# First stage of a four-layer block: fp32 offset convolution on row tiles, hat products in PSUM, bias products moved, stores in pieces, two read queues

### What is the reference?

```python
x = x + _L0_conv_ref(_ln_c(x), ...)          # LayerNorm over channels first
# inside:
v = jnp.einsum('oc,nchw->nohw', Wv, x)
offsets = _conv2d(x, off_w, off_b)           # 3x3, padding 1
aw = jax.nn.sigmoid(_conv2d(x, attn_w, attn_b))
...                                          # xp, yp: the grid plus the offsets
sampled = corner(y0, x0, wy0 * wx0) + corner(y0, x1, wy0 * wx1) + corner(y1, x0, wy1 * wx0) + corner(y1, x1, wy1 * wx1)
head_out = jnp.einsum('nhckxy,nhkxy->nhcxy', sampled, awr)
combined = head_out.reshape(N, OUT, Ho, Wo_sp)
return jnp.einsum('oc,nchw->nohw', Wo, combined)
```

### Which lines change?

- Convolution: weights and inputs stay fp32 in one copy each; the image halves are two row tiles of 64 rows, each with a product of its own per tap, taken in turn. The split of the weights and the subtractions for the low parts are gone. The padded input's first block is copied by ScalarE, the second by VectorE.
- The 16 bias products come after the convolution instead of inside the first LayerNorm; their weights have a buffer of their own.
- The convolution result is stored per chunk in two pieces, one for each block.
- The row hat times the attention weight is written to a PSUM tensor `YW` (banks 3 to 5) and read from there by the hat products.
- The sampled sums are stored in partition order and read back by sixteen transfers, eight issued by SyncE and eight by ScalarE; the output product of a block waits for its own eight.

```diff
+        PSA = ctx.enter_context(nc.psum_tensor("psall", [P, 8 * BLK], F32))
+        PS = [PSA[:, i * BLK:(i + 1) * BLK] for i in range(8)]
...
+        def comb_rows(hf, n):
+            return half(XC, hf)[:, n * HPIX:(n + 1) * HPIX]
+
+        def acc_rows(hf, n):
+            return dram(acc_d, (hf * 8 + n) * HD * HPIX, [[16 * HD * HPIX, HEADS], [HPIX, HD], [1, HPIX]])
...
             for ch in range(2):
-                sp.wait_ge(S["co_done"], 4 * (ch + 1))
-                sp.dma_start(conv_d[ch * CCH:(ch + 1) * CCH, :], CO[:, ch, :]).then_inc(S["co_stored"], 16)
-                sp.wait_ge(S["co_stored"], 16 * (ch + 1))
+                for b in range(NB):
+                    sp.wait_ge(S["co_done"], 4 * ch + 2 * (b + 1))
+                    sp.dma_start(conv_d[ch * CCH:(ch + 1) * CCH, :].rearrange("c (h x) -> c h x", h=HALVES)[:, :, b * BLK:(b + 1) * BLK],
+                                 CO[:, ch, :].rearrange("c (h x) -> c h x", h=HALVES)[:, :, b * BLK:(b + 1) * BLK]).then_inc(
+                                     S["co_stored"], 16)
+                sp.wait_ge(S["co_stored"], 32 * (ch + 1))
...
-            for hf in range(HALVES):
-                sp.dma_start(half(XC, hf).rearrange("p (n x) -> p n x", x=HPIX),
-                             dram(acc_d, hf * C * COLS, [[HPIX, C], [C * HPIX, 8], [1, HPIX]])).then_inc(S["comb_loaded"], 16)
+            for n in range(8):
+                sp.dma_start(comb_rows(0, n), acc_rows(0, n)).then_inc(S[f"comb_loaded{n // 4}"], 16)
...
+            act.wait_ge(S["acc_stored"], 16)
+            for n in range(8):
+                act.dma_start(comb_rows(1, n), acc_rows(1, n)).then_inc(S[f"comb_loaded{n // 4}"], 16)
...
-                if i == 0:
-
-                    pe.wait_ge(S["l1w_loaded"], 32)
-                    for n in range(E * HCH):
-                        mm = nc.tensor.matmul(PS[5][:, n:n + 1], L1W[:, n * P:(n + 1) * P], LN1[0:C, n // HCH:n // HCH + 1], start=True, stop=True)
-                    mm.then_inc(S["lnb_ready"], 1)
...
-            pe.wait_ge(S["zp_ready"], 4)
-            pe.wait_ge(S["conv_w_ready"], 2)
-            for g in range(8):
-                chunk, hf, b = g // 4, g // 2 % 2, g % 2
-                if g >= 4:
-                    pe.wait_ge(S["co_done"], g - 3)
+            pe.wait_ge(S["conv_w_loaded"], 16)
+            for g in range(0, 8, 2):
+                chunk, b = g // 4, g // 2 % 2
+                if chunk == 0:
+                    pe.wait_ge(S["zp_ready"], b + 1)
+                else:
+                    pe.wait_ge(S["co_done"], g - 2)
                 for tap in range(TAPS):
-                    zv = ZP[hf][:].rearrange("c (n y x) -> c n y x", n=HIMG, y=P18)
-                    win = zv[:, 2 * b:2 * b + 2, tap // 3:tap // 3 + H, tap % 3:tap % 3 + W]
-                    for part, cw in enumerate((CWH, CWL)):
+                    for hf in range(HALVES):
+                        win = half(ZP, hf).rearrange("c (n y x) -> c n y x", n=HIMG, y=P18)[
+                            :, 2 * b:2 * b + 2, tap // 3:tap // 3 + H, tap % 3:tap % 3 + W]
                         o = (tap * 2 + chunk) * CCH
-                        mm = nc.tensor.matmul(PS[g % 4][0:CCH, :], cw[:, o:o + CCH], win, start=(tap == 0 and part == 0),
-                                              stop=(tap == TAPS - 1 and part == 1))
-                mm.then_inc(S["conv_ready"], 1)
+                        mm = nc.tensor.matmul(PS[(g + hf) % 4][0:CCH, :], half(CW, hf)[:, o:o + CCH], win, start=(tap == 0),
+                                              stop=(tap == TAPS - 1))
+                        if tap == TAPS - 1:
+                            mm.then_inc(S["conv_ready"], 1)
+            pe.wait_ge(S["l1w_loaded"], 32)
+            for n in range(E * HCH):
+                mm = nc.tensor.matmul(PS[5][:, n:n + 1], L1W[:, n * P:(n + 1) * P], LN1[0:C, n // HCH:n // HCH + 1], start=True, stop=True)
+            mm.then_inc(S["lnb_ready"], 1)
...
-            pe.wait_ge(S["comb_loaded"], 32)
             for b in range(NB):
+                pe.wait_ge(S[f"comb_loaded{b}"], 128)
                 nc.tensor.matmul(PS[b][:], BD[:, P:2 * P], blk(XC, b), start=True, stop=True).then_inc(S["mix_ready"], 1)
...
+            YW = PSA[:, 3 * BLK:3 * BLK + TAPS * HPIX]
+
             def weight(n):
 
                 ny, nx = SHIFTS[n]
                 if nx == 0:
                     dve.wait_ge(S["hat_ready"], 2 if ny == 0 else 2 + len(DISP) + ny)
-                    ch.link(dve.tensor_tensor(HYS[:, ny, :], HYS[:, ny, :], aw, ALU.mult))
+                    if n:
+                        dve.wait_ge(S["prd_ready"], n)
+                    ch.link(dve.tensor_tensor(YW, HYS[:, ny, :], aw, ALU.mult))
                 if ny == 0:
                     dve.wait_ge(S["hat_ready"], 3 + nx)
                 if n >= 3:
                     dve.wait_ge(S["amp_ready"], n - 2)
-                dve.tensor_tensor(PRD[n % 3], HYS[:, ny, :], HXS[:, nx, :], ALU.mult).then_inc(S["prd_ready"], 1)
+                dve.tensor_tensor(PRD[n % 3], YW, HXS[:, nx, :], ALU.mult).then_inc(S["prd_ready"], 1)
```

More of the change, by code:

```diff
@@ L161, in sem @@
             return ctx.enter_context(nc.semaphore(name))
-        PS = [ctx.enter_context(nc.psum_tensor(f"ps{i}", [P, BLK], F32)) for i in range(8)]
+        PSA = ctx.enter_context(nc.psum_tensor("psall", [P, 8 * BLK], F32))
+        PS = [PSA[:, i * BLK:(i + 1) * BLK] for i in range(8)]
         X = sb("X", [P, COLS])
@@ L211, in program @@
         GAIN = sb("GAIN", [P, 2])
-        CWH = sb("CWH", [P, TAPS * CONV_OUT], F32R)
-        CWL = sb("CWL", [P, TAPS * CONV_OUT], F32R)
+        CW = sb("CW", [P, TAPS * CONV_OUT])
+        L1W = sb("L1W", [C, E * HID])
         CB = sb("CB", [CCH, 2])
-        ZP = [sb(f"ZP{hf}", [P, HIMG * P18 * P18], F32R) for hf in range(HALVES)]
+        ZP = sb("ZP", [P, HIMG * P18 * P18])
         FAR = sb("FAR", [P, 2])
@@ L246, in program @@
         assert arena_at[0] <= 20300, arena_at
-        L1W = ARENA[0:C, TAPS * CONV_OUT:TAPS * CONV_OUT + E * HID]
         MW = ARENA[:, TAPS * CONV_OUT + E * HID:TAPS * CONV_OUT + E * HID + MW_COLS]
@@ L371, in program @@
             far_in far_ready far_known vimg_loaded gen_step
-            gain_ready lnb_ready l1w_loaded exp_all x_loaded const_loaded route_loaded mix_loaded conv_w_loaded setup_done conv_w_ready
+            gain_ready lnb_ready l1w_loaded exp_all x_loaded const_loaded route_loaded mix_loaded conv_w_loaded setup_done
             ln_centred ln_xc ln_sq ln_var ln_veps var2_ready dev2_ready ln_rstd ln_rb ln_bc z_ready x_ready
-            zp_hi zp_ready conv_ready co_done v_ready vpad_done co_stored off_loaded vpad_stored win_loaded
-            hat_ready prd_ready amp_ready smp_ready smp_used psmp_ready psmp_used samp_done acc_stored comb_loaded mix_ready
+            zp_ready conv_ready co_done v_ready vpad_done co_stored off_loaded vpad_stored win_loaded
+            hat_ready prd_ready amp_ready smp_ready smp_used psmp_ready psmp_used samp_done acc_stored comb_loaded0 comb_loaded1 mix_ready
             logits_ready exp_in exp_done gate_ready wt_ready wts_ready
@@ L387, in program @@
         w_d = nc.dram_tensor("w_rows", (E, P, WT_COLS), F32).ap()
-        acc_d = nc.dram_tensor("acc_scratch", (C, N_IMG * PIX), F32).ap()
+        acc_d = nc.dram_tensor("acc_scratch", (P, HD * HPIX), F32).ap()
         def dram(t, off, ap):
@@ L406, in img, with zp_in @@
             return blk(t, b).rearrange("c (n y x) -> c n y x", n=2, y=H)
-        def zp_in(hf, b, part):
-            v = half(ZP[hf], part).rearrange("c (n y x) -> c n y x", n=HIMG, y=P18)
+        def zp_in(b):
+            v = ZP.rearrange("c (n y x) -> c n y x", n=HIMG, y=P18)
             return v[:, 2 * b:2 * b + 2, 1:1 + H, 1:1 + W]
+        def comb_rows(hf, n):
+            return half(XC, hf)[:, n * HPIX:(n + 1) * HPIX]
+        def acc_rows(hf, n):
+            return dram(acc_d, (hf * 8 + n) * HD * HPIX, [[16 * HD * HPIX, HEADS], [HPIX, HD], [1, HPIX]])
         block = ctx.enter_context(nc.Block())
@@ L421, in _ @@
             sp.dma_start(CST[:], d["cst"][:, 0:int(C_END)]).then_inc(S["const_loaded"], 16)
-            sp.dma_start(ARENA[:, 0:TAPS * CONV_OUT], d["conv_w"]).then_inc(S["conv_w_loaded"], 16)
+            sp.dma_start(CW[:], d["conv_w"]).then_inc(S["conv_w_loaded"], 16)
             for t, n in ((BD, "bd"), (CB, "conv_b"), (L1B, "l1b")):
@@ L473, in _ @@
                                           S["win_loaded"], 16)
-            sp.wait_ge(S["lnb_ready"], 1)
             for ch in range(2):
-                sp.wait_ge(S["co_done"], 4 * (ch + 1))
-                sp.dma_start(conv_d[ch * CCH:(ch + 1) * CCH, :], CO[:, ch, :]).then_inc(S["co_stored"], 16)
-                sp.wait_ge(S["co_stored"], 16 * (ch + 1))
+                for b in range(NB):
[4 more added lines that the diff above has]
+                sp.wait_ge(S["co_stored"], 32 * (ch + 1))
```

(52 more changed lines are left out.)

### Where does the old version spend its time?

The page is one execution under the profiler, slowest core; times in us unless marked ns, Lnnn a source line. Parts: engine busy times, 40 slices in busy tenths (PEclk is TensorE's granted clock), DMA queues, the critical chain, the costliest instruction groups (busy, mean ns, idle before and its releaser), DMA issues.

```text
span 859.4 us, 11707 instructions
## 1 busy us (share of the span) xinstructions
PE 673.5 (78%) x4011; PEld 387.8 (45%) x4011; DVE 482.5 (56%) x764; ACT 291.9 (34%) x523; POOL 283.6 (33%) x227
## 2 busy tenths in 40 slices
PE   6990978737999689997559983999848635999992
PEld 5660867514333443333334432433313334888872
DVE  2302999815445555454999982554575663455441
ACT  1214800003565136634642000456362022444440
POOL 5000366601000311123966941001102403666641
PEclk9995899956999769996999995799969656999996
DMA  7254500010000000001200001000000035776733
GB/s 203 68 99 85 219 1 1 1 49 1 25 21 25 3 8 22 23 22 49 82 1 2 0 0 50 8 26 24 25 0 1 0 101 213 230 242 240 230 101 79
DMA packets 41178, 55.46 MB, mean 65 GB/s; under 512 B 11248, under 2 KB 32368, under 8 KB 40912
## 3 DMA queue, kind: packets, MB, share of 16 engines
q1 hardware_dynamic: 38632, 50.98, 20.4%
q0 software_dynamic: 2496, 3.84, 1.3%
HBM read 46.21 MB, written 13.31 MB: 69 GB/s over the span
## 4 chain that ended last, share of the span: by engine, by line
PE 57%; DVE 22%; DMA 6%; POOL 5%; issue 4%; ACT 3%; SPq 1%; DVEq 0%; POOLq 0%; ACTq 0%
PE ps L895 11%; PE ps L901 10%; PE ps L1117 7%; DVE ARENA L1518 5%; PE ps L952 4%; PE ps L1033 4%; PE ps L1139 4%; POOL RSTD L581 2%; PE ps L889 2%; POOL ARENA L627 2%; PE ps L1106 2%; PE ps L850 2%; DVE ARENA L1550 2%; DVE ARENA L1414 2%; PE ps L874 2%
## 5 line engine op out<-in xcount | busy, mean ns | idle before, releaser
L691 ACT ACTIVATE SQ<-ps 128x512 f32<-128x512 f32 x16 | 9.6, 597 | 225.6 <-PE ps L850 225.6
L705 ACT ACTIVATE GELT<-ps,B 128x512 f32<-128x512 f32 x96 | 58.2, 689 | 35.0 <-PE ps L895 34.9
L895 PE MATMUL ps<-Z,EW 64*128 64x512 f32 x256 | 69.6, 665 | 0.0
L581 POOL TENSOR_TENSOR RSTD<-VEPS,NEGHALF 128x8 f32<-128x8 f32 x16 | 27.1, 1708 | 127.2 <-DVE VEPS L1190 117.8
L1330 DVE SCALAR_TENSOR_TENSOR HWTT<-ps,B,HWTT 128x512 f32<-128x512 f32 x48 | 36.0, 751 | 56.6 <-PE ps L901 55.9
L1117 PE MATMUL ps<-ARENA 64*128 64x128 f32 x468 | 63.8, 284 | 0.0
L1625 DVE TENSOR_TENSOR ARENA<-ARENA,ps 128x512 f32<-128x512 f32 x39 | 26.8, 688 | 62.7 <-ACT ARENA L831 62.7
L1117 PEld LDWEIGHTS ps<-ARENA 64*128 64x128 f32 x468 | 56.2, 191 | 2.9 <-issue 0.2
L674 POOL DMA_INDIRECT GZ<-z_rows,ROWS x39 | 37.9, 972 | 57.7 <-PE ps L1106 30.4
L1550 DVE TENSOR_TENSOR ARENA<-ARENA,ps 128x1024 f32<-128x1024 f32 x48 | 54.4, 1209 | 3.2 <-ACT ps L770 3.2
L1326 DVE COPY HWTT<-ps 128x512 f32<-128x512 f32 x48 | 33.2, 692 | 40.1 <-PE ps L889 39.4
(11 more groups left out here) (244 smaller groups left out, 1408.6 us busy)
## 6 DMA issues: line engine op xcount, KB each, us to landing
ARENA<-w_rows SPq DMA_DIRECT2D x39, 576.0 KB
EW<-in_experts SPq DMA_DIRECT2D x24, 128.5 KB, 2.1
w_rows<-in_swiglu SPq DMA_DIRECT2D x2, 1536.0 KB
z_rows<-ARENA SPq DMA_DIRECT2D x4, 512.0 KB, 4.5
ARENA<-v_scratch SPq DMA_DIRECT2D x32, 55.0 KB
conv_scratch<-ARENA SPq DMA_DIRECT2D x2, 864.0 KB
ARENA<-conv_scratch SPq DMA_DIRECT2D x8, 216.0 KB, 5.7
EW<-in_experts SPq DMA_DIRECT2D x24, 64.0 KB, 1.8
```

What stands on the lines that cost most here:

```text
L581: pool.tensor_tensor(RSTD[:, gs], VEPS[:, gs], NEGHALF[:, gs], ALU.pow).then_inc(S["ln_rstd"], 1)
L705: act.activation(GEL[u % 8], PS[u % 4][:], ACT.Gelu, bias=B1[:, bass.ds(i * 8 + (m * 16 + (u // 8) * 2 + chunk), 1)]).then_inc(S["gelu_don ...
L895: nc.tensor.matmul(PS[2 * chunk + hf][:], half(w1, hf)[:, chunk * P:(chunk + 1) * P], half(blk(Z, b), hf), start=True, stop=True).then_inc ...
```

### How long did it take before?

| what | value |
|---|---|
| time, median of 3 runs | 859.66 us (856.3 to 859.89) |
| the profiled execution | 861.18 us, its span 859.4 us |
| TensorE, busy | 673.5 us, 78% of the span |
| VectorE, busy | 482.5 us, 56% |
| ScalarE, busy | 291.9 us, 34% |
| GpSimd, busy | 283.6 us, 33% |
| TensorE / VectorE, busy in 40 to 60 us | 20.00 / 0.00 us |
| TensorE / VectorE, busy in 120 to 140 us | 17.74 / 19.97 us |

### What was expected?

In the first 190 us, TensorE up to the offsets, VectorE through 25 sampling shifts, then transfers around the sampled values set the end. Gains 5 + 1.3 + 0.5 + 10 + 1 = 17.8 us gave 842 us, range 836 to 851.

### Faster or slower?

Run time went down by 2.9%.

The changed kernel takes 832.54 us (median of 4 runs, 831.47 to 834.75) against 857.98 (856.05 to 859.89) of the kernel before (now four runs): a ratio of 0.9707, 95% interval 0.9672 to 0.9742. The profiled execution took 834.75 us, its span is 832.9 against 859.4.

A forecast was written before the change was run, and what follows sets the result against it.

The forecast's parts named there:

- all five terms of the sum: Gains added up: front 5, convolution 1.3, offsets out 0.5, sampling 10, GpSimd adds left at the end 1 us.
- the sampling: 25 sampling shifts: hat products fall from 1.83 to about 1.36 us; 10 us counted, plus 1 us for GpSimd adds.
- the last adds: End of the sampling: the GpSimd adds left there should quicken too, gain 1 us.
- the deduction for TensorE: Sampling: VectorE's 11.8 us saving counted as 10, since TensorE's nine products per shift lie close behind.
- The front: Up to the convolution: moved bias products, no weight split or four subtractions ahead; convolution starts 5 us earlier.
- the bound at 18.90: Front: second scale row copied by 18.90 us; with bias products moved, transposes start about 3.5 us earlier.
- The convolution: 36 overlapping fp32 pairs at 34.6 us plus 1.6 us for a slow group, against 37.45 before; gain 1.3 us.
- the price of a pair of products: Convolution: two pairs take 1.92 us in the experts' first layer, so 36 pairs take 34.6 us.
- a slow beginning: Convolution: 1.6 us added for one slow group, as an experts' group took 3.53 us just after an idle stretch.
- The offsets on their way: After the convolution: half-length last store perhaps saves 1.2 us, two evictions cost 0.7 us; gain 0.5 us.
- The sampled values: Transfers after sampling: sixteen small reads on two queues, more issues but earlier first half; no net gain counted.
- The danger named for the other side: Convolution: halves do not overlap, 72 products take 69 us, ending at about 875 us; chance of slower 0.06.

### Why was the prediction right in direction and too small?

The time was put at 842 us and came out at 832.5. Hat products freed of the GpSimd adds, bias products out of the way and overlapping halves of the convolution were the right mechanisms for the three large gains, but all five terms of the sum were mis-sized, one with the wrong sign, and 17.8 us of forecast gain stand against 25.4.

**The main cause of the outcome is the sampling: 15.5 of the 26.5 us by which the span shrank.** The forecast was 11 us: hat products with one operand in PSUM no longer slowed by the GpSimd adds, 11.8 us less on VectorE, cut to 10 because TensorE was thought to lie close behind, and 1 us for the last adds. With the weighted row hat written back to SBUF and nothing else undone, the kernel took 846.0 us instead of 832.5, and the stretch from the first hat product to the merge of the sums 86.9 instead of 71.6. With the operands still in SBUF, but GpSimd's adds cut to one column, a hat product took 1.35 us instead of 1.83: the cost was waiting for the adds. Two steps of the forecast failed. The five row-hat products were put at nothing; they also met the adds and went from 9.9 to 7.1 us, though both their operands stayed in SBUF: the shorter adds are in their way less (the second of the five starts 0.23 us before an add ends, in the kernel before 1.2 us). And the deduction for TensorE, 1.8 us, was too large: VectorE shed 12.4 us on the hat products, 15.2 with the row hats, and waited for TensorE only 0.96 us, at the end. That TensorE lies close behind was right: with the adds cut down, its sums set the pace and the stretch took 69.4 us. The last adds gave the 1 us that was counted for them (2.5 us from VectorE's last product to the merge, before 3.5).

**The front, up to the start of the convolution: forecast 5 us, measured 6.9.** Of this 3.5 us were put down to the bias products, with the scale of the second block, ready at 18.90, as the next bound; the rest to the split of the weights into two parts and the subtractions for the low parts. With the bias products alone put back, the convolution started at 27.91 us against 27.89 before. So dropping the split and the subtractions won nothing while the bias products stood ahead, and moving these was worth the whole 6.9 us once the split was gone. The step that failed was to take the bound at 18.90 as fixed. It moved to 16.38, since VectorE no longer had the split of the weights to do ahead of the variance and the scale.

**The convolution: forecast 1.3 us, measured 5.8.** The overlap of the two halves was right: with the halves one after the other it took 51.0 us instead of 31.6. The step that failed was the price of a pair of products. It was taken from the first layer of the experts, where TensorE runs such pairs in groups between other products: 1.92 us for two pairs, 0.96 a pair; here 36 pairs took 31.64, 0.88 a pair. The starts of the records show the difference. In such a group of the kernel before, records on the same rows start at 217.31, 217.84, 218.27 and 218.70 us and the next shape at 219.23: steps of 0.53, 0.43, 0.43 and 0.52, two to a product. In the convolution 69 of 71 steps are 0.43, so a pair takes 0.86, and the 0.2 us that a group of the experts loses at its two edges was counted for every two pairs. Further, 1.6 us were added for a slow beginning, after an experts' group that ran at a granted clock of 0.50; here the lower level ended early (0.85 in the mean over the first 3 us, 1.00 from then on), and 31.64 less 36 times 0.86 leaves 0.7 us for it.

**The offsets on their way: forecast a gain of 0.5 us, measured a loss of 2.0.** From the convolution's end to the last store it took 0.5 us more (0.7 forecast), the store 0.6 less (1.2 forecast), and the last reads of the offsets, for which no change was forecast, 9.06 us instead of 7.04. With one store per chunk instead of pieces they still took 8.97, so the pieces are not to blame, and the cause is open.

**The sampled values: forecast nothing, measured 1.8 us.** The store took 2.64 us instead of 6.06, which was not foreseen; whether its shape or the order of the rows in DRAM made it faster is open. The small reads gave as much back: from the store's end to the output product it took 8.1 us (151.16 to 159.28), before 4.8 (180.81 to 185.58), since ScalarE spends about 0.7 us on each of its issues. Waiting by block then saved 1.7 us, as only the second block's product was left (2.09 us instead of 3.80).

The danger named for the other side, that the halves would not overlap, did not come.

### What carries over to other kernels?

A mean that lies between two durations is to be taken apart: the hat products ran at 1.35 us or waited out a GpSimd add, and with one operand in PSUM all 25 ran at 1.35 us. When work is taken off a path, look at what bounds it next, and ask whether the same change moves that bound as well: the front gave 6.9 us and not the 5 forecast for that reason. A duration taken from another place in the kernel brings its neighbours with it: a pair of products took 0.96 us between other shapes and 0.86 in a long run of its own.

### What did the runs show of the hardware?

- VectorE and GpSimd wait for each other's whole instruction when a VectorE product reads two SBUF operands: 2.39 us instead of 1.35 for the product, 3.35 instead of 2.37 for the add. Without full adds beside it, such a product takes 1.35 us too. Where both wait in turn, both engines lose.
- Two fp32 products on different halves of the rows run at the same time: in the changed kernel the two records of a pair start within 0.01 us of each other and the next pair's after 0.43, the step of one half alone.
- Products on different halves of the rows start out of program order: in the run with the halves in turn, bias products began at 69.54 us while convolution products that stand ahead of them began at 69.97, 70.40 and 70.83. The Trainium skill, in TensorE: Matmul & The Clock Gate, section "Part 3: Packing small matmuls — row/col tiling", states that matmuls start and end in program order; this trace differs in the starts, and the measurement decides.
- The column of the granted clock is to be read beside the durations: the two products for the values took 3.47 us in the kernel before, at 1.00 by that column, and 3.41 in the changed kernel, at 0.50. The durations agree, the column does not: the trace of the kernel before holds no value of the clock ahead of 27.4 us, and the column shows 1.00 there. So the 1.00 for these products is no measurement.
